# Reordered opening of a transformer block on eight cores: maxima, moments, loads, and 82 unused matmuls

## The chip, the cores and the metric

The kernel runs on all 8 NeuronCores of one Trainium2 chip; each core computes its own query rows and none talks to another. The metric is the device time in microseconds of the slowest core, as the median of several executions. The engines of a core are TensorE (PE, matmuls, with the weight loads as PEld), VectorE (DVE), ScalarE (ACT), GpSimd (POOL) and SyncE (SP), whose queue issues every DMA here. Each runs its own instructions strictly in the order in which they were written and waits on semaphores for the others.

## What is computed

For x of shape (8, 1024, 512), float32, with 16 heads of 32:

```python
h = layernorm(x)
q, k, v = split(h @ in_proj_weight.T)          # per head
x = x + softmax(causal(q @ k.T / sqrt(32))) @ v @ out_proj_weight.T
y = layernorm(x)
# a gated recurrence over the batch axis (8 steps), state c starting from in_c
f, i = sigmoid(y_t @ wf.T + c @ uf.T + bf), sigmoid(y_t @ wi.T + c @ ui.T + bi)
g = tanh(y_t @ wc.T + c @ uc.T + bc)
c = f * c + i * g
out = x + tanh(y @ wo.T + c_final @ uo.T + bo)
```

## The kernel before

A core owns 128 of the 1024 query rows of each of the 8 batches (B), but computes keys and values of all tokens. Every float32 operand is split into two float16 parts (high and low), and a product is made of three passes of float16 matmuls (`three_pass`). Work is cut into 32 groups of four heads (n = 4 b + g, b the batch), and each group into eight units of 128 keys (u).

The order of all work is written out by hand in `timeline()`: a list of stages such as `("keys", n, half, part)`. Each engine's program is the same list, filtered to the stages in which it has a part (`run`). Moving a stage in the list so moves it in every engine's queue. The opening, ahead of the first scores, is: `first_loads`; four rounds of weights (`weight_tops`: VectorE takes the largest absolute value of a weight matrix; `weight_turn`: one small TensorE matmul spreads it over the partitions; `weight_split` and `weight_low`: scaling and splitting); the statistics of batch 0 (`token_stats`, `first_moments`), its normalisation and split (`first_normalise`, `first_high`, `first_low`), its turning by TensorE transposes (`first_turn`) and the copies of those out of PSUM (`first_copy`); then `keys(0, half)`, `queries(0)`, `keys(1, half)`, and a loop over t = 0 to 7 with the values of batch 0 (`values_in`, `values_low`).

In that loop also stand the row maxima of group 0, which the softmax subtracts: `max_chunk(0, k)` for k = 0 to 5, `max_parts(0)` (two tiny VectorE operations that split the maxima into `mparts`) and `max_rows(0)` (TensorE turns them, ScalarE copies them into `qs`; the first scores wait for that copy). And the loop holds the preparation of batch 1 (`SECOND_AT`): its moments are made by VectorE and GpSimd, stored by SyncE to DRAM (`token_moments`), read back spread over all partitions (`moments_in`), and then for each of four chunks of 128 features `center`, `scale`, `chunk_high`, `remainder`. Of batch 1, VectorE centers chunks 0 and 2, GpSimd chunks 1 and 3; chunks 2 and 3 lie in memory that holds a weight matrix before, so they are loaded late (`second_loads`, after `w_done` 2). The DMA part of stage `masks` waits for the masks to be made and loads the first two pieces of the feed-forward weights.

Behind the opening the groups follow one another. TensorE computes `scores`, the keys two groups ahead, the maxima one group ahead and the values of the next batch; VectorE masks, maximises and subtracts; ScalarE makes the exponentials; GpSimd their low parts. `keys_low(n, 1)` has twelve DMA issues on SyncE that stack the keys in `ks`; for n = 0 and n = 1 they are in the opening.

Names for the reading of rows: L848 is `weight_turn`, L783 the transposes, L772 the matmuls of `three_pass` (`ps<-xn,w_in` keys and queries, `ps<-w_in,xn` values), L889 `max_rows`, L873 and L879 `max_chunk` (L1474 and L1478 on VectorE), L906 and L908 `scores`, L924 `values`; on VectorE L1379 `weight_tops`, L1421 `center`, L1428 `scale`, L1452 `values_low`, L1447 `keys_low`, L1488 and L1489 `max_parts`, L1336 `token_stats`; on GpSimd L1195 makes `identb`, L1254 `weight_low`, L1271 `center`; on ScalarE L1049 `chunk_high`; on SyncE L623 the store of the moments, L631 the read, L646 the `ks` issues. In a name of the trace `ps<-xn,w_in` is output, then inputs.

Of the kernel before, what the change touches and what calls it, by code (L numbers as in the profile page):

```python
# [26 lines left out]
P = 128  # L27
# [5 lines left out]
EC = E // P  # L33
# [19 lines left out]
WORK, MAXB, SCB, PVB = 0, 3, 5, 7  # L53
# [10 lines left out]
ROUNDS = ((0, 1), (1, 2), (2, 3), (3, 5))  # L64
MADE_SELECT, MADE_FIRST, MADE_SHIFTS, MADE_ONES, MADE_ZEROS, MADE_ALL = 11, 12, (13, 15, 16), 14, 17, 18

# [62 lines left out]
def timeline():  # L129
# [3 lines left out]
    def add(*step):  # L133
        steps.append(step)
# [5 lines left out]
    def second_batch(at):  # L140

        for stage, e in SECOND_AT.get(at, ()):
            add(stage, *(1, e)[:1 if e is None else 2])

    def weights(r):
        add("weight_tops", r)
        add("weight_turn", r)
        add("weight_split", r)
# [4 lines left out]
    def first_tiles(half, *stages):  # L153
        for t in range(half * TT // 2, (half + 1) * TT // 2):
            for stage in stages:
                add(stage, t)

    weights(0)
    add("token_stats", 0, 0)
    add("token_stats", 0, 1)  # L160
# [12 lines left out]
    first_tiles(1, "first_turn", "first_copy")  # L173
    add("fill_ones", 0)
    weights(1)
    add("shift_rows", 1)
    keys(0, 1)
    add("keys_low", 0, 1)
    add("weight_low", 1)
    weights(2)  # L180
    add("queries", 0)
# [5 lines left out]
    add("masks")  # L187
    add("second_loads")
    add("weight_low", 2)
# [6 lines left out]
    for t in range(TT):  # L196
        if t:
            add("values_low", 0, t - 1)
        second_batch(t - TT)
        for part in range(2):  # L200
            add("values_in", 0, t, part)
        if t == TT - 1:
            add("max_rows", 0)
        if t == 0:
            add("token_stats", 1, 2)
            add("token_stats", 1, 3)
            add("token_moments", 1)
            add("moments_in", 1)
            add("keys_low", 1, 1)
            add("fill_probabilities")  # L210
        if t == 3:
            add("weight_split", 3)
            add("weight_low", 3)
        for k in FIRST_MAX_AT.get(t, ()):
            add("max_chunk", 0, k)
        if t == 6:
            add("max_parts", 0)
    add("values_low", 0, TT - 1)
# [133 lines left out]
def build(nc, a):  # L352
    with ExitStack() as ctx:
# [38 lines left out]
        identb = sb("identb", [P, P], BF16)  # L392
# [78 lines left out]
        ps = ctx.enter_context(nc.psum_tensor("ps", [P, 8, E], F32))  # L471
# [61 lines left out]
        def run(stages):  # L533
            for stage, *at in TIMELINE:
                if stage in stages:
                    stages[stage](*at)
# [17 lines left out]
        def _(sp):  # L554
# [102 lines left out]

            def masks():

                sp.wait_ge(masks_made, 2)  # L660
                load_piece(0)
                load_piece(1)
# [64 lines left out]
            def output(b):  # L727
# [5 lines left out]
                 "moments_in": moments_in, "load_chunk": load_chunk, "keys_low": keys_low,  # L733
                 "queries_stack": queries_stack, "masks": masks, "piece_top": piece_top, "piece_low": piece_low,
                 "heads_norm": heads_norm, "add_own": add_own,
# [5 lines left out]
        def _(pe):  # L741
# [44 lines left out]
            def xn_until(b, e, tiles=TT):  # L786

                if b:
                    pe.wait_ge(xn_done, chunk_index(b, e) + 1)
                else:  # L790
                    for s in range(2):
                        pe.wait_ge(first_turned[s], tiles // 2)

            def first_turn(t):
# [195 lines left out]
            def output_c():  # L990
# [3 lines left out]
                for e in range(EC):  # L994
# [5 lines left out]

            run({"weight_turn": weight_turn, "piece_turn": piece_turn, "first_turn": first_turn, "queries": queries, "keys": keys, "values_in": values_in, "max_chunk": max_chunk,
                 "max_rows": max_rows, "scores": scores, "values": values, "heads_turn": heads_turn,
# [677 lines left out]
```

## Time and profile before

| | |
|---|---|
| timed, 3 executions | 872.18, 876.88, 882.39 us; median 876.88 |
| the profiled execution | 883.24 us; span of its slowest core (core 2) 881.5 |
| spans of its eight cores | 861.0 to 881.5 us |
| mean granted TensorE clock of the cores | 0.949 to 0.964 of full |
| TensorE, VectorE, ScalarE, GpSimd busy on core 2 | 85%, 61%, 52%, 43% of the span |
| DMA on core 2 | 119.71 MB, mean 136 GB/s |

The page tells busy time of engines over the whole span; where a stretch stands still, the timelines of the engines tell who waited for whom. In a timeline row the bracket at the end is the idle time of that engine just before the row and what ended it. The duration of a row with xN covers N instructions. Which of TensorE's two clock levels (1.2 and 2.4 GHz) a stretch ran at is read from the granted clock (0.5 or 1.0) and from the durations of matmuls of one size.

### The profile page before, as it was taken

To read this page: it belongs to the slowest core of one execution; us is meant where nothing else is said; L and a number is where in the kernel's file an instruction comes from. 1 tells how busy PE (TensorE), PEld (TensorE's weight loads), DVE (VectorE), ACT (ScalarE), POOL (GpSimd) and SP (SyncE) were. 2 spreads that over 40 slices of the span, in tenths; PEclk is the share of its full clock that TensorE was granted. 3 is DMA by queue.
4 is the path that set the end of the run, shared out by engine and by line. 5 is a ranking of instruction groups with operands and counts; after the bars stand their busy time and mean duration, and the time that the engine had idled before them with its cause. 6 is when DMAs were issued, how large, how long until landed. Compare 5 with 4: busy or idle time off the path is not lost.

```text
span 881.5 us, 21007 instructions; the slowest of 8 cores (861.0 to 881.5 us)
## 1 busy us (share of the span) xinstructions
PE 748.0 (85%) x8242; PEld 472.7 (54%) x8242; DVE 534.8 (61%) x1220; ACT 460.5 (52%) x940; POOL 380.2 (43%) x374
## 2 busy tenths in 40 slices
PE   1586979896899588989999998999969898999992
PEld 1252435453555254645555554555534568999991
DVE  6786947762876286668747866764634524344347
ACT  3323546553666265658757666865736653233223
POOL 5425626742765185457727745762323430000002
PEclk9979889998999699999999999999979999999997
DMA  8626265764468545656674655634554710300002
GB/s 255 199 66 192 59 183 140 180 156 139 106 172 181 125 109 166 162 183 170 211 220 113 195 139 166 192 106 125 188 170 131 238 56 14 122 2 2 2 3 96
DMA packets 74658, 119.71 MB, mean 136 GB/s; under 512 B 26176, under 2 KB 37440, under 8 KB 72512
## 3 DMA queue, kind: packets, MB, share of 16 engines
q1 hardware_dynamic: 74560, 118.37, 47.1%
q8 instruction: 66, 1.08, 0.6%
q14 instruction: 32, 0.26, 0.1%
HBM read 75.28 MB, written 14.74 MB: 102 GB/s over the span
## 4 chain that ended last, share of the span: by engine, by line
PE 47%; DVE 15%; SPq 12%; DMA 11%; issue 7%; POOL 5%; ACT 4%; DVEq 0%; ACTq 0%; POOLq 0%
PE ps L772 37%; SPq L646 9%; DMA piece<-in_w_ff 4%; PE ps L924 3%; PE ps L906 2%; PE ps L879 2%; DMA ks<-kstage 2%; POOL pt L1288 2%; DVE xt L1428 2%; DMA moments<-moments_dram 1%; DVE mparts L1489 1%; DVE kstage L1447 1%; POOL xn L1281 1%; DVE unmaxed L1474 1%; DMA moments_dram<-token_moments 1%
## 5 line engine op out<-in xcount | busy, mean ns | idle before, releaser
L1288 POOL TENSOR_TENSOR pt<-p,pt 128x512 f16<-128x512 f32 (+7 forms) x256 | 202.2, 798 | 285.9 <-ACT p L1101 285.5
L772 PE MATMUL ps<-xn,w_in 128*128 128x512 f16 (+1 forms) x1152 | 223.3, 342 | 2.0 <-DVE xn L1368 1.8
L1098 ACT ACTIVATE pt<-ps,exp_scale 128x512 f16<-128x512 f32 (+7 forms) x256 | 128.3, 501 | 143.9 <-PE ps L908 143.8
L772 PE MATMUL ps<-w_in,xn 128*128 128x512 f16 x768 | 191.4, 389 | 10.9 <-DVE kstage L1447 10.9
L1478 DVE CUSTOM_DVE_ANT_0 unmaxed<-ps,mask_q,mx_from 128x512 bf16<-128x512 f32 x128 | 95.1, 750 | 95.9 <-PE ps L879 94.0
L1101 ACT ACTIVATE p<-ps,exp_scale 128x512 f32<-128x512 f32 (+7 forms) x256 | 129.2, 505 | 14.7 <-POOL pt L1288 14.6
L772 PEld LDWEIGHTS ps<-xn,w_in 128*128 128x128 f16 x1152 | 92.3, 102 | 79.6 <-issue 18.2
L772 PEld LDWEIGHTS ps<-w_in,xn 128*128 128x128 f16 x768 | 73.5, 99 | 90.7 <-DVE kstage L1447 13.5
L924 PEld LDWEIGHTS ps<-v,pt 128*128 128x128 f16 x2048 | 93.2, 98 | 50.8 <-issue 6.3
L924 PE MATMUL ps<-v,pt 128*128 128x65 f16 x2048 | 105.3, 194 | 4.0 <-POOL pt L1288 3.9
L906 PE MATMUL ps<-qs,ks 128*128 128x128 f16 (+7 forms) x1024 | 79.3, 198 | 5.3 <-ACT qs L1084 3.9
L1447 DVE TENSOR_TENSOR kstage<-ps,kstage 128x512 f16<-128x512 f32 x64 | 43.9, 686 | 58.2 <-ACT kstage L1065 58.2
L1158 ACT ACTIVATE xs<-ps,gate_bias,gate_scale 128x128 f32<-128x128 f32 x96 | 36.9, 453 | 80.1 <-PE ps L772 80.1
L879 PE MATMUL ps<-ks,qs 96*128 96x512 f16 x128 | 49.7, 391 | 27.7 <-DVE mx_late L1474 26.3
L772 PE MATMUL ps<-v,xn 128*128 128x128 f16 x1152 | 68.4, 219 | 0.0
L772 PE MATMUL ps<-kstage,w_in 128*128 128x128 f16 x1152 | 68.2, 219 | 0.0
L772 PEld LDWEIGHTS ps<-v,xn 128*128 128x128 f16 x1152 | 65.3, 98 | 0.2
L772 PEld LDWEIGHTS ps<-kstage,w_in 128*128 128x128 f16 x1152 | 65.3, 98 | 0.2
L1271 POOL TENSOR_TENSOR xt<-xt,moments 128x1024 f32<-128x1024 f32 x25 | 59.8, 2392 | 12.1 <-DMA xt<-in_x_t 6.8
L906 PEld LDWEIGHTS ps<-qs,ks 128*128 128x128 f16 x1024 | 53.5, 98 | 20.5 <-ACT qs L1084 13.9
L1303 POOL TENSOR_TENSOR pt<-pt,xt 128x512 f32<-128x512 f32 x4 | 6.0, 1502 | 129.3 <-ACT xt L1174 129.3
L1078 ACT ACTIVATE v<-ps 128x512 f16<-128x512 f32 x64 | 39.1, 611 | 42.1 <-PE ps L772 41.5
(138 smaller groups left out, 973.4 us busy)
## 6 DMA issues: line engine op xcount, KB each, us to landing
ks<-kstage SPq DMA_DIRECT2D x384, 64.0 KB, 2.0
piece<-in_w_ff SPq DMA_DIRECT2D x64, 256.0 KB, 4.9
xt<-in_x_t SPq DMA_DIRECT2D x26, 512.0 KB, 5.2
xs<-in_x_nat SPq DMA_DIRECT2D x24, 512.0 KB, 6.9
ff_dram<-piece_parts SPq DMA_DIRECT2D x32, 256.0 KB, 4.1
moments<-moments_dram SPq DMA_DIRECT2D x7, 1024.0 KB, 7.1
pt<-in_x_nat SPq DMA_DIRECT2D x8, 512.0 KB, 8.9
xn<-ff_dram SPq DMA_DIRECT2D x4, 1024.0 KB, 10.3
```

What stands on the lines that cost most here:

```text
L646: sp.dma_start(ks_v[r * D:(r + 1) * D, n % K_SLOTS, h], kstage_v[h * D:(h + 1) * D, l]).then_inc(k_stacked, 16)
L772: last = nc.tensor.matmul(out, lhs(x, e), rhs(y, e), start=start and e == 0 and k == 0, stop=stop and e == EC - 1 and k == len(PASSES) - 1 ...
L879: nc.tensor.matmul(ps[:, MAXB + count % 2, :], qs[0:3 * D, b % 2, g, h, :], ks_v[0:3 * D, n % K_SLOTS, h, 0:HALF], start=True, stop=True). ...
L906: nc.tensor.matmul(bank[:, h, 0:NQ - u * OWN], ks_v[:, n % K_SLOTS, h, u * P:(u + 1) * P], qs[:, b % 2, g, h, u * OWN:NQ], start=h == 0, s ...
L924: last = nc.tensor.matmul(bank[:, h], pt_v[:, u, l, h, :], v_v[:, b % 2, u, g * HG + h, :], start=(u, h, l) == (0, 0, 0), stop=(u, h, l) = ...
L1078: nc.scalar.activation(v_v[:, b % 2, t, :, 0:D], work(use).rearrange("p (h d) -> p h d", h=H), ACT.Copy).then_inc(v_high, 1)
L1098: nc.scalar.activation(pt_v[:, u, 0, :, u * OWN:NQ], bank, ACT.Exp, scale=exp_scale[:, 0:1])
L1101: nc.scalar.activation(p32[:, count % 2, :, 0:columns], bank, ACT.Exp, scale=exp_scale[:, 0:1]).then_inc(exp_done, 1)
L1271: nc.gpsimd.tensor_tensor(chunk_at(b, e), chunk_at(b, e), moments_v[:, 0], ALU.subtract).then_inc(centered, 1)
L1288: nc.gpsimd.tensor_tensor(pt_v[:, u, 1, :, u * OWN:NQ], p32[:, count % 2, :, 0:NQ - u * OWN], pt_v[:, u, 0, :, u * OWN:NQ], ALU.subtract). ...
L1447: nc.vector.tensor_tensor(kstage_v[:, 1, cols], work(USE["keys", n, half]), kstage_v[:, 0, cols], ALU.subtract).then_inc(k_done, 1)
L1478: nc.vector.tensor_tensor_reduce(unmaxed[:, count % 2], ps[:, MAXB + count % 2, :], mask_q[:, 0:HALF], -1.0 / SHIFT_ROW, mx_from[:, h:h + ...
```

## The change

Five places in `timeline()` and one new TensorE stage:

- `keep_busy(count)`: TensorE waits until `identb` is made (`made` at 9) and then runs `count` matmuls of 512 columns from `identb` into the PSUM bank `PVB`, which nobody reads before the first `values` writes it anew. Twenty stand ahead of `weights(0)`, 32 behind it, 8 ahead of `weights(1)` and 22 ahead of `weights(2)`.
- `max_parts(0)` moves from the end of step t = 6 to the beginning of step t = 5, ahead of `center` and `scale` of batch 1's chunk 0 in VectorE's queue.
- `second_loads` (two chunks of batch 1, two pairs of token tiles of batch 2) moves from ahead of `keys(1, 0)` to step t = 0, behind `token_moments(1)`, `moments_in(1)` and `keys_low(1, 1)`.
- The DMA part of `masks` gets a name of its own, `first_pieces`, and goes behind `second_loads`. ScalarE's part of `masks` stays.

```diff
--- before.py
+++ after.py
@@ -62,7 +62,7 @@
 
 TOPS_AT, TOPS_SKIP, SPLITS_AT, SCALE_LATER = (1, 6, 7), ((1, 1), (2, 1)), (0, 6), 4
 ROUNDS = ((0, 1), (1, 2), (2, 3), (3, 5))
-MADE_SELECT, MADE_FIRST, MADE_SHIFTS, MADE_ONES, MADE_ZEROS, MADE_ALL = 11, 12, (13, 15, 16), 14, 17, 18
+MADE_BUSY, MADE_SELECT, MADE_FIRST, MADE_SHIFTS, MADE_ONES, MADE_ZEROS, MADE_ALL = 9, 11, 12, (13, 15, 16), 14, 17, 18
 
 MAX_AT = {2: (0, 1), 3: (2,), 4: (3,), 5: (4, 5)}
 FIRST_MAX_AT = {2: (0, 1), 3: (2, 3), 4: (4, 5)}
@@ -155,7 +155,9 @@
             for stage in stages:
                 add(stage, t)
 
+    add("keep_busy", 20)
     weights(0)
+    add("keep_busy", 32)
     add("token_stats", 0, 0)
     add("token_stats", 0, 1)
     add("first_moments", 0)
@@ -172,11 +174,13 @@
     add("keys_low", 0, 0)
     first_tiles(1, "first_turn", "first_copy")
     add("fill_ones", 0)
+    add("keep_busy", 8)
     weights(1)
     add("shift_rows", 1)
     keys(0, 1)
     add("keys_low", 0, 1)
     add("weight_low", 1)
+    add("keep_busy", 22)
     weights(2)
     add("queries", 0)
     add("weight_tops", 3)
@@ -185,7 +189,6 @@
     add("queries_stack", 0, 1)
     add("weight_turn", 3)
     add("masks")
-    add("second_loads")
     add("weight_low", 2)
     add("shift_rows", 2)
     keys(1, 0)
@@ -196,6 +199,8 @@
     for t in range(TT):
         if t:
             add("values_low", 0, t - 1)
+        if t == 5:
+            add("max_parts", 0)
         second_batch(t - TT)
         for part in range(2):
             add("values_in", 0, t, part)
@@ -207,14 +212,14 @@
             add("token_moments", 1)
             add("moments_in", 1)
             add("keys_low", 1, 1)
+            add("second_loads")
+            add("first_pieces")
             add("fill_probabilities")
         if t == 3:
             add("weight_split", 3)
             add("weight_low", 3)
         for k in FIRST_MAX_AT.get(t, ()):
             add("max_chunk", 0, k)
-        if t == 6:
-            add("max_parts", 0)
     add("values_low", 0, TT - 1)
 
     later = normalisation()
@@ -655,7 +660,7 @@
                         sp.dma_start(qs[r * D:(r + 1) * D, b % 2, :, h], qstage[h * D:(h + 1) * D, l]
                                      ).then_inc(q_stacked, 16)
 
-            def masks():
+            def first_pieces():
 
                 sp.wait_ge(masks_made, 2)
                 load_piece(0)
@@ -731,7 +736,7 @@
             run({"first_loads": first_loads, "first_low": first_low_, "weight_low": weight_low,
                  "second_loads": second_loads, "token_stats": token_stats, "token_moments": moments_out,
                  "moments_in": moments_in, "load_chunk": load_chunk, "keys_low": keys_low,
-                 "queries_stack": queries_stack, "masks": masks, "piece_top": piece_top, "piece_low": piece_low,
+                 "queries_stack": queries_stack, "first_pieces": first_pieces, "piece_top": piece_top, "piece_low": piece_low,
                  "heads_norm": heads_norm, "add_own": add_own,
                  "ln2_turn": ln2_turn, "load_ff": load_ff, "load_x2": load_x2, "output": output})
             sp.wait_ge(out_stored, 16 * B)
@@ -791,6 +796,13 @@
                     for s in range(2):
                         pe.wait_ge(first_turned[s], tiles // 2)
 
+            def keep_busy(count):
+
+                pe.wait_ge(made, MADE_BUSY)
+                for _ in range(count):
+                    nc.tensor.matmul(ps[:, PVB, :], identb[:, :], identb[:, :].unsqueeze(1).broadcast_to([P, EC, P]),
+                                     start=True, stop=True)
+
             def first_turn(t):
 
                 use = USE["first_turn", t]
@@ -998,7 +1010,7 @@
                                       True, True, (e,))
                 last.then_inc(work_ready, 1)
 
-            run({"weight_turn": weight_turn, "piece_turn": piece_turn, "first_turn": first_turn, "queries": queries, "keys": keys, "values_in": values_in, "max_chunk": max_chunk,
+            run({"keep_busy": keep_busy, "weight_turn": weight_turn, "piece_turn": piece_turn, "first_turn": first_turn, "queries": queries, "keys": keys, "values_in": values_in, "max_chunk": max_chunk,
                  "max_rows": max_rows, "scores": scores, "values": values, "heads_turn": heads_turn,
                  "ln2_turn": ln2_turn, "project_out": project_out, "gate_x": gate_x, "gate_c": gate_c,
                  "output_x": output_x, "output_c": output_c})
```

## Rows read from the trace of the kernel before

**Rows 1.** Page, part 1, all engines: busy us (share of span) xinstructions

```profile
PE 748.0 (85%) x8242; PEld 472.7 (54%) x8242; DVE 534.8 (61%) x1220; ACT 460.5 (52%) x940; POOL 380.2 (43%) x374
```

**Rows 2.** Timeline of TensorE, core 2: start, us, instructions [idle before <-releaser]

```profile
9.96 0.26 PE L848 MATMUL ps<-identb,top 128*128 128x128 bf16 x1 [9.96 <-DVE top L1379]
18.34 1.01 PE L783 MATMUL ps<-ident,v 128*128 128x128 f16 x8 [8.12 <-POOL v L1245]
...
27.43 5.28 PE L772 MATMUL ps<-xn,w_in 128*128 128x512 f16 x12 [1.77 <-DVE xn L1368]
...
34.13 1.09 PE L783 MATMUL ps<-ident,v 128*128 128x128 f16 x16 [0.20 <-DVE kstage L1447]
...
38.51 2.75 PE L772 MATMUL ps<-xn,w_in 128*128 128x512 f16 x12
47.50 0.26 PE L848 MATMUL ps<-identb,top 128*128 128x128 bf16 x1 [6.24 <-DVE top L1379]
47.91 5.28 PE L772 MATMUL ps<-xn,w_in 128*128 128x128 f16 x48
...
53.19 5.61 PE L772 MATMUL ps<-xn,w_in 128*128 128x512 f16 x24
...
88.50 0.27 PE L889 MATMUL ps<-ident,mparts 128*32 128x128 f16 x1 [7.45 <-DVE mparts L1489]
88.81 2.72 PE L772 MATMUL ps<-xn,w_in 128*128 128x512 f16 x6
91.32 0.63 PE L906 MATMUL ps<-qs,ks 128*128 128x128 f16 x4
...
100.42 0.39 PE L879 MATMUL ps<-ks,qs 96*128 96x512 f16 x1 [1.66 <-DVE mx_late L1474]
...
108.02 2.84 PE L772 MATMUL ps<-xn,w_in 128*128 128x128 f16 x48
```

**Rows 3.** Timeline of TensorE on core 0: `keys(0,1)`

```profile
38.39 4.44 PE L772 MATMUL ps<-xn,w_in 128*128 128x512 f16 x12
```

**Rows 4.** Timeline of GpSimd, core 2

```profile
3.00 0.30 POOL L1195 TENSOR_SCALAR_AFFINE_SELECT identb<-identb 128x128 bf16<-128x128 bf16 x1
...
74.37 4.07 POOL L1254 TENSOR_TENSOR w_o<-v,w_o 128x2048 f16<-128x2048 f32 x1 [5.69 <-ACT w_o L1019]
81.67 3.38 POOL L1271 TENSOR_TENSOR xt<-xt,moments 128x1024 f32<-128x1024 f32 x1 [3.22 <-DMA moments<-moments_dram]
```

**Rows 5.** Timeline of VectorE, core 2

```profile
51.09 0.15 DVE L1379 TENSOR_REDUCE top<-c_start 128x1 f32<-128x4 f32 x1
...
76.56 0.69 DVE L1452 TENSOR_TENSOR v<-ps,v 128x512 f16<-128x512 f32 x1 [1.04 <-ACT v L1078]
81.63 1.23 DVE L1421 TENSOR_TENSOR xt<-xt,moments 128x1024 f32<-128x1024 f32 x1 [4.38 <-DMA moments<-moments_dram]
82.89 3.25 DVE L1428 TENSOR_TENSOR xt<-xt,moments 128x1024 f32<-128x1024 f32 x1
...
86.23 2.12 DVE L1489 TENSOR_TENSOR mparts<-mxall,mparts 128x4 f16<-128x4 f32 x1
...
98.48 0.68 DVE L1447 TENSOR_TENSOR kstage<-ps,kstage 128x512 f16<-128x512 f32 x1
...
120.89 1.28 DVE L1336 BATCH_NORM_STATS2 stats<-xs 128x6 f32<-128x512 f32 x2 [8.33 <-DMA xs<-in_x_nat]
```

**Rows 6.** Timeline of ScalarE, core 2

```profile
86.17 1.06 ACT L1049 ACTIVATE xn<-xt 128x1024 f16<-128x1024 f32 x1 [7.05 <-DVE xt L1428]
```

**Rows 7.** Timeline of SyncE's DMA issues, core 2; us is the time of issuing

```profile
65.78 0.45 SPq L623 DMA_DIRECT2D moments_dram<-token_moments  x1
75.39 0.33 SPq L631 DMA_DIRECT2D moments<-moments_dram  x1
75.76 7.53 SPq L646 DMA_DIRECT2D ks<-kstage  x12
```

**Rows 8.** Tile moments_dram, core 2: the time of its transfers

```profile
DMA to landing us min/median/max: 1.6/6.4/9.6
```

## Prediction

> **What bounds the kernel now.** I read the page first, then the timelines of TensorE, VectorE, GpSimd, ScalarE and the DMA queue over the first 130 us, then the same stretch on other cores. The page is to show that TensorE is the busiest engine over the whole span [rows 1]; the change touches only the opening, so the question is what the opening costs and whether what is won there is still there at the end.
>
> The TensorE timeline shows two things. First, its level of clock is visible in the durations: twelve 512-column matmuls take 5.28 us at 27.43 (440 ns each, the 1.2 GHz level) and 2.75 us at 38.51 (229 ns, the 2.4 GHz level) [rows 2]. In this trace the granted clock is put down as full from the start, but the first long matmuls run at the low level, so durations are what to read there. The level is low again at 47.91 (48 matmuls of 128 columns in 5.28 us, against 2.84 at 108.02) after 6.24 us of idleness, and again at 88.81 after 7.45 us; after the 48 matmuls it is high (24 in 5.61 at 53.19) [rows 2]. Second, the engine stands still from 81.05 to 88.50, and what ends that is VectorE's `mparts` [rows 2], though nothing in `mparts` is long: VectorE stood 4.38 us before its `center` at 81.63, waiting for the moments of batch 1, and only then did `center`, `scale` (3.25 us) and the 2.12 us of `mparts` in order [rows 5]. ScalarE is in the same line: its `chunk_high` at 86.17 waited for that `scale` [rows 6], and the copy of the maxima comes behind it. The moments are late because of the queue: SyncE issues their store at 65.78, behind six loads, and can issue the read only at 75.39, 9.6 us later; the shortest such store in the trace took 1.6 us [rows 7, 8]. From 81.63 on VectorE is the engine that leads: TensorE waits for it again at 100.42 [rows 2].
>
> **The change part by part, on the profiled core (883.24 us, span 881.5; the three timed runs have a median of 876.88, so this one lies 0.7% above it, and differences are carried over in us).**
>
> *The 20 unused matmuls ahead of `weight_turn(0)`.* They may start when identb is made, at 3.30 [rows 4]. All at the low level they would take 20 x 0.44 = 8.8 us and end at 12.1; if the level rises after r us of them, 4.6 + 0.48 r. The rise came within the 5.7 us between 47.50 and 53.19 [rows 2]; r = 5.7 gives 7.3 us and an end at 10.6. `weight_turn(0)` was issued at 9.96, and VectorE, in order, waits for it, so with it the statistics and all that follows. Bounds: 0 and +2.1 us. I take **+0.4**, between the 0.65 of r = 5.7 and nothing, with which a rise before 4.4 us would end.
>
> *The 32 behind it.* At the high level 32 x 0.229 = 7.3 us, from about 10.7 to 18.0; the first tile comes at 18.34 [rows 2], so it is covered by the wait for the tiles. At the low level they would take 14.1 us and end near 26.5: that is a rival below. What they could win is that `keys(0,0)` at 27.43 runs at the high level (5.28 to 2.75). Bounds: 0 and -2.5. Between 18.0 and 27.43 TensorE has only the short transposes of four tiles, eight in a row, and on core 0 some 3 us with one small matmul in them, behind such transposes, were enough to lose the level: its `keys(0,1)` took 4.44 us where core 2's took 2.75 [rows 2, 3]. I take **0**. The Trainium skill, TensorE: Matmul & The Clock Gate, Part 4, says that transposes in TensorE's own mode do not count as busy for the clock. By that rule the level is gone by 27.43 and the gain is 0; by the rows of core 2, where 38.51 is still high after transposes and a gap, up to 2.5 could stand. It bears on the chance of the second rival only.
>
> *The 8 ahead of `weight_turn(1)`.* 1.8 us at the high level, in the 3.3 us between the end of the transposes at 35.22 and `keys(0,1)` at 38.51, in which only the matmul of `weight_turn(1)` stands [rows 2]; 3.5 us at the low one, +0.4. Core 2 had the high level there already: **0** on it, up to -1.7 on a core like core 0.
>
> *The 22 ahead of `weight_turn(2)`.* 5.0 us in the 6.24 of idleness [rows 2]. `queries(0)` then runs at the high level, 2.84 instead of 5.28. What comes next is late before all of that is won: `weight_turn(3)` needs VectorE's last maximum, which ends at 51.24 [rows 5], so `keys(1,0)` can start at 51.6 instead of 53.19. **-1.6**; bounds 0 (level not kept) and -2.4.
>
> Up to here -1.2: TensorE's stretch of keys and values, which has no idle time of note, ends at 79.9 instead of 81.05, and VectorE's and ScalarE's parts in it move with it.
>
> *Loads behind the moments (`second_loads`, `first_pieces`).* Six issues (two pieces, two chunks, two pairs of tokens, 2.5 MB) leave SyncE's queue ahead of the store of the moments and go behind the twelve `ks` issues of `keys_low(1,1)`. The store is issued at 65.78 - 1.2 = 64.6 and lands after 1.6 us (nothing large before it) to 9.6 us (as now) [rows 7, 8]; the read of it took 6.2 us, so the moments are there between 72.4 and 80.4 instead of 81.6. I take the lower end, since the loads were what lay before it. VectorE reaches `center(1,0)` behind `values_low(0,5)`, which starts at 76.56 now: 77.25 - 1.2 = 76.0 [rows 5]. So moments at 72.4 are early enough by 3.6 us and the new start of `center` is 76.0, not 81.63: 5.6 us, in which the 1.2 above is contained. GpSimd is free for its own `center` at 78.44 - 1.2 = 77.2 [rows 4], so the overlap that makes `scale` 3.25 long stays. The moved chunks: the twelve `ks` issues take 7.5 us [rows 7], behind the read at about 66.5, so the chunks are issued at about 74; GpSimd wants its second one at 77.2 + 3.4 = 80.6 [rows 4], 6 us later. The pieces and tokens are first read some 8 us after that or later. I cost this at nothing; if the chunks land late, a rival has it.
>
> *`max_parts(0)` ahead of `center`.* Its two operations leave the stretch in which GpSimd works beside VectorE, where the second took 2.12 us [rows 5], and go to a place where VectorE had over a microsecond of idleness. The line from `center` to `keys_low(2,0)` is 98.48 - 81.63 = 16.85 us [rows 5]; without the 2.2 us of `max_parts` it is 14.65. TensorE does `max_rows` at once after the last values, and the part of `keys(2,0)` that now runs cold for 2.72 us between the maxima and the first scores [rows 2] is done before ScalarE has copied the maxima: `center` 76.0 + 1.2 + 3.25 for `scale` + 1.06 for `chunk_high` [rows 5, 6] + two copies of 0.6 gives first scores at 82.8 instead of 91.32. But VectorE leads from there: it reaches `keys_low(2,0)` at 76.0 + 14.65 = 90.65 instead of 98.48, and TensorE's wait that ended at 100.42 ends some 7.8 us earlier, longer by what the scores came sooner.
>
> **Sum:** 5.6 + 2.2 = **7.8 us**. Behind it SyncE's `ks` issues and the loads of tokens that VectorE waits for at 120.89 (8.33 us of idleness [rows 5]) follow VectorE's `keys_low`, so the stall stays as long and moves forward; nothing later waits for a fixed time. 883.24 - 7.8 = 875.4 for such an execution, and 876.88 - 7.8 = **869.1** against the median, 0.9% faster.
>
> **The rivals.**
> - *More is won.* `keys(0,0)` keeps the high level, or the slowest core is one like core 0, which also gains up to 1.7 us in `keys(0,1)` [rows 3]. For it: core 2's level outlived the transposes and the gap ahead of 38.51 [rows 2]. Against it: the sparse transposes, and VectorE, which has its own work beside `keys(0,0)`. 7.8 + 2 = 9.8 us: 867.1.
> - *A new wait takes the place of the old.* The store of the moments takes its 9.6 us again, because its small pieces were slow and not the queue, or the moved chunks become what `center` waits for. `center` starts at 80.4 instead of 76.0, so 3.4 us are left: 873.5. Against it: 1.6 us in the same trace [rows 8].
> - *The gain is given back.* The wait for tokens at 120.89 grows by what came earlier, if those loads hang on something that has not moved: 876.9. Against it: they sit behind `ks` issues that have moved.
> - *Slower: the fillers run at the low level.* 52 of them stand in the two first runs. If the level does not rise, `weight_turn(0)` waits until 12.1 (+2.1), the first tile until 26.5 (+6 more), the 8 cost 0.4, and the 22 end at 50.9 and cost 3.4: 12.0 us lost against 5.6 - 1.2 + 2.2 = 6.6 won, 5.4 us slower: 882.3. It decides when the fillers cost more than 6.6, which is when the level has not risen before about half of the 32 are through. Against it: every unbroken run of matmuls in the opening reaches the high level within about 5.7 us.
>
> **How the numbers follow.** Forecast 0.52 (6 to 9 us won: 868 to 871); more won 0.24 (9 to 12: 865 to 868); new wait 0.12; given back 0.06; slower by fillers or otherwise 0.06. About 1% is what a measurement of this kernel can tell from no change. The first rival is nearly all beyond 1% (8.8 us), of the forecast a quarter: faster 0.38. Slower by over 1% needs more than the fillers' rival gives: 0.04. The rest, 0.58, is within 1%. The range leaves out little of either end, with some 3 us on each side for the spread of the timed runs (872.18 to 882.39): 862 to 877.
>
> **What would show it.** Right: a TensorE granted clock of full level from about 7 to 18 us, `weight_turn(0)` at 10.0 to 10.6, `queries(0)` in about 2.9 us, the moments read issued near 66, no idleness before `max_rows(0)`, the first scores near 83, and VectorE busy without a gap from about 76. Wrong: first transposes later than 19; `center` still waiting for the moments; GpSimd waiting for a chunk; or equal shifts at 100 us that shrink by 200 us.

## The result and the profile after

The changed kernel takes 872.51 us (median of 15 runs) against 879.54 for the kernel before (15 runs): ratio 0.9912, 95% interval 0.9885 to 0.994. The ratios here leave out the slow executions, four of the fifteen of the changed kernel, in which the cores of one die ran longer at a lower granted clock; so 0.9912 is not the quotient of the two medians (0.9920). Timed once more the changed kernel gave 0.993, interval 0.9904 to 0.9956. Forecast was 7.8 us of 876.88, 0.9911.

The page, its first line and part 1:

```profile
span 869.1 us, 21171 instructions; the slowest of 8 cores (856.8 to 869.1 us)
...
PE 761.1 (88%) x8324; PEld 476.2 (55%) x8324; DVE 536.6 (62%) x1220; ACT 461.6 (53%) x940; POOL 380.4 (44%) x374
```

TensorE on core 1, the slowest of this execution (start, us, instructions). L803 are the unused matmuls; L860, L788, L777, L901, L918, L891 are the L848, L783, L772, L889, L906, L879 of [rows 2]:

```profile
3.35 6.26 PE L803 MATMUL ps<-identb 128*128 128x512 bf16 x20 [3.35 <-POOL identb L1207]
10.33 0.22 PE L860 MATMUL ps<-identb,top 128*128 128x128 bf16 x1 [0.72 <-DVE top L1391]
10.39 7.07 PE L803 MATMUL ps<-identb 128*128 128x512 bf16 x32
18.67 0.61 PE L788 MATMUL ps<-ident,v 128*128 128x128 f16 x8 [1.21 <-POOL v L1257]
...
27.76 4.27 PE L777 MATMUL ps<-xn,w_in 128*128 128x512 f16 x12 [1.77 <-DVE xn L1380]
...
37.82 2.75 PE L777 MATMUL ps<-xn,w_in 128*128 128x512 f16 x12
40.40 4.91 PE L803 MATMUL ps<-identb 128*128 128x512 bf16 x22
...
47.04 2.84 PE L777 MATMUL ps<-xn,w_in 128*128 128x128 f16 x48
...
79.13 0.24 PE L901 MATMUL ps<-ident,mparts 128*32 128x128 f16 x1
79.31 1.75 PE L777 MATMUL ps<-xn,w_in 128*128 128x512 f16 x6
84.87 0.44 PE L918 MATMUL ps<-qs,ks 128*128 128x128 f16 x4 [3.81 <-ACT qs L1096]
...
85.17 2.56 PE L777 MATMUL ps<-xn,w_in 128*128 128x512 f16 x6
...
94.47 0.39 PE L891 MATMUL ps<-ks,qs 96*128 96x512 f16 x1 [1.79 <-DVE mx_late L1486]
```

The first twenty fillers take 6.26 us, which is the low level turning into the high one on the way, and the 32 take 7.07 us, all high. `keys(0,0)` at 27.76 still takes 4.27 us; `keys(0,1)` 2.75 and `queries(0)` 2.84. There is no idle time before `max_rows(0)` at 79.13 (7.45 us in [rows 2]). In its place stand 3.81 us before the first scores, and behind them the low level is back: six matmuls in 2.56 us at 85.17, for 1.75 at 79.31. Core 5, with 1.04 us of such idleness, runs its six in 1.46. The granted clock inside the idle time and behind it (us, length, then busy us of PE, PEld, DVE, ACT, POOL, then PEclk, DMA share, GB/s):

```profile
82.00:84.00 2.00, 0.00 (x0) 0.00 (x0) 2.00 (x3) 1.36 (x2) 0.23 (x1) 0.81 0.02 9
86.00:88.00 2.00, 2.00 (x11) 0.94 (x9) 1.97 (x2) 1.83 (x4) 1.60 (x2) 0.50 0.00 0
```

VectorE answers to [rows 5]:

```profile
73.11 2.85 DVE L1501 TENSOR_TENSOR mparts<-mxall,mparts 128x4 f16<-128x4 f32 x1
75.87 0.68 DVE L1464 TENSOR_TENSOR v<-ps,v 128x512 f16<-128x512 f32 x1
76.47 2.85 DVE L1433 TENSOR_TENSOR xt<-xt,moments 128x1024 f32<-128x1024 f32 x1
79.36 3.25 DVE L1440 TENSOR_TENSOR xt<-xt,moments 128x1024 f32<-128x1024 f32 x1
...
101.68 0.17 DVE L1501 TENSOR_TENSOR mparts<-mxall,mparts 128x4 f16<-128x4 f32 x1
...
114.57 1.29 DVE L1348 BATCH_NORM_STATS2 stats<-xs 128x6 f32<-128x512 f32 x2 [7.96 <-DMA xs<-in_x_nat]
```

`center` starts at 76.47 (81.63 before) with nothing to wait for. But `mparts` at 73.11 takes 2.85 us, more than the 2.12 it took before, though the same operation takes 0.17 us for the next group (101.68); and `center` takes 2.85 instead of 1.23. GpSimd shows why ([rows 4] before):

```profile
71.86 4.07 POOL L1266 TENSOR_TENSOR w_o<-v,w_o 128x2048 f16<-128x2048 f32 x1 [6.37 <-ACT w_o L1031]
75.89 2.35 POOL L1283 TENSOR_TENSOR xt<-xt,moments 128x1024 f32<-128x1024 f32 x1
```

Its `weight_low(3)` ends at 71.86 + 4.07 = 75.93, and `mparts` at 73.11 + 2.85 = 75.96; on every core of `after` and `again` (below) the two ends lie 0.02 to 0.03 us apart. Its `center` ends at 78.24, and VectorE's, at 79.32, is done 1.1 us after that, about what it took where it started first (1.23, [rows 5]). So these operations of VectorE don't slow down beside GpSimd's, they wait for its end. `values_low` at 75.87, one of whose two inputs is in PSUM, takes its 0.68 us beside GpSimd all the same. That is the exclusive lock on the shared port pair of which the Trainium skill tells (SBUF — State Buffer, "SBUF: two separate sides").

ScalarE, `chunk_high(1,0)`, then the copy of the last values (left out) and that of the maxima, in this order; and SyncE's issues ([rows 6, 7] before):

```profile
82.64 1.06 ACT L1061 ACTIVATE xn<-xt 128x1024 f16<-128x1024 f32 x1 [5.94 <-DVE xt L1440]
...
84.22 0.59 ACT L1096 ACTIVATE qs<-ps 32x512 f16<-32x512 f32 x1
```

```profile
62.06 0.39 SPq L628 DMA_DIRECT2D moments_dram<-token_moments  x1
63.67 0.33 SPq L636 DMA_DIRECT2D moments<-moments_dram  x1
64.05 7.38 SPq L651 DMA_DIRECT2D ks<-kstage  x12
71.47 1.07 SPq L578 DMA_DIRECT2D v<-in_x_t  x2
```

The store of the moments is done within 1.61 us of its issue; before it was 9.6 us. What TensorE waits for until 84.87 is ScalarE, which waits for VectorE's `scale` ahead of its copy of the maxima.

To compare kernels I take the mean over the eight cores of the start of four TensorE rows in each profile (us): `weight_turn(3)`, the first scores, and two waits for VectorE: the one that ended at 100.42 [rows 2] and the same one a group of heads later, behind VectorE's stall for tokens [rows 5]:

| kernel | weight_turn(3) | first scores | first wait ends | second wait ends |
|---|---|---|---|---|
| before, profile shown | 52.73 | 90.67 | 99.76 | 124.67 |
| control (before again) | 52.67 | 90.39 | 99.50 | 124.05 |
| after | 51.11 | 84.77 | 95.16 | 120.54 |
| again (after again) | 50.77 | 84.18 | 94.51 | 119.56 |
| order_only | 52.49 | 85.82 | 96.45 | 121.11 |
| loads_only | 52.50 | 85.96 | 96.45 | 121.49 |
| parts_only | 52.55 | 88.09 | 99.25 | 123.93 |
| fill_only | 51.08 | 88.88 | 98.03 | 123.24 |
| fill_first | 52.81 | 86.14 | 96.69 | 121.19 |
| fill_last | 50.44 | 83.57 | 93.95 | 119.22 |
| rows_early | 50.67 | 79.93 | 94.38 | 119.34 |
| wlow_early | 51.12 | 80.95 | 92.57 | 117.63 |
| best | 50.03 | 79.27 | 91.18 | 115.81 |

Each kernel has one profile here, the kernel before and the changed one two. Those two differ at the first wait by 0.26 us (before) and 0.65 us (after), and at `weight_turn(3)` by 0.06 and 0.34, so a difference of some 0.6 us or less between two kernels at these rows tells nothing.

### The profile page after: what moved, and what is told of

The parts are those of the page before. It is cut to its first block, busy times and chain, and to the rows that moved or that the text cites. A ratio compares the mean times of both kernels' runs of the same rounds, so it can differ in the third digit from the quotient of the medians.

```text
span 869.1 us, 21171 instructions; the slowest of 8 cores (856.8 to 869.1 us)
## 1 busy us (share of the span) xinstructions
PE 761.1 (88%) x8324; PEld 476.2 (55%) x8324; DVE 536.6 (62%) x1220; ACT 461.6 (53%) x940; POOL 380.4 (44%) x374
## 3 DMA queue, kind: packets, MB, share of 16 engines
q8 instruction: 66, 1.08, 0.5%
## 4 chain that ended last, share of the span: by engine, by line
PE 52%; DVE 16%; SPq 8%; issue 8%; DMA 7%; POOL 5%; ACT 4%; DVEq 0%; ACTq 0%; POOLq 0%
PE ps L777 41%; SPq L651 7%; PE ps L936 3%; DMA piece<-in_w_ff 3%; PE ps L891 2%; PE ps L918 2%; DVE mparts L1501 2%; POOL pt L1300 2%; POOL xn L1293 1%; PE ps L885 1%; DVE xt L1440 1%; DVE v L1464 1%; DMA xs<-in_x_nat 1%; DMA xt<-in_x_t 1%; DVE kstage L1459 1%
## 5 line engine op out<-in xcount | busy, mean ns | idle before, releaser
L777 PE MATMUL ps<-xn,w_in 128*128 128x512 f16 (+1 forms) x1152 | 216.7, 334 | 1.9 <-DVE xn L1380 1.8
L777 PE MATMUL ps<-w_in,xn 128*128 128x512 f16 x768 | 192.9, 391 | 11.2 <-DVE kstage L1459 11.2
L777 PEld LDWEIGHTS ps<-xn,w_in 128*128 128x128 f16 x1152 | 89.1, 99 | 77.4 <-issue 15.0
L777 PEld LDWEIGHTS ps<-w_in,xn 128*128 128x128 f16 x768 | 73.8, 99 | 91.5 <-DVE kstage L1459 13.2
L918 PE MATMUL ps<-qs,ks 128*128 128x128 f16 (+7 forms) x1024 | 78.8, 197 | 9.9 <-ACT qs L1096 8.4
L891 PE MATMUL ps<-ks,qs 96*128 96x512 f16 x128 | 49.5, 389 | 23.3 <-DVE mx_late L1486 21.6
L777 PE MATMUL ps<-v,xn 128*128 128x128 f16 x1152 | 68.4, 219 | 0.0
L777 PE MATMUL ps<-kstage,w_in 128*128 128x128 f16 x1152 | 68.2, 219 | 0.0
L918 PEld LDWEIGHTS ps<-qs,ks 128*128 128x128 f16 x1024 | 53.0, 98 | 24.9 <-ACT qs L1096 18.9
L777 PEld LDWEIGHTS ps<-v,xn 128*128 128x128 f16 x1152 | 65.4, 98 | 0.2
L777 PEld LDWEIGHTS ps<-kstage,w_in 128*128 128x128 f16 x1152 | 65.3, 98 | 0.2
```

Source lines behind the costliest of these rows:

```text
L777: last = nc.tensor.matmul(out, lhs(x, e), rhs(y, e), start=start and e == 0 and k == 0, stop=stop and e == EC - 1 and k == len(PASSES) - 1 ...
L891: nc.tensor.matmul(ps[:, MAXB + count % 2, :], qs[0:3 * D, b % 2, g, h, :], ks_v[0:3 * D, n % K_SLOTS, h, 0:HALF], start=True, stop=True). ...
L918: nc.tensor.matmul(bank[:, h, 0:NQ - u * OWN], ks_v[:, n % K_SLOTS, h, u * P:(u + 1) * P], qs[:, b % 2, g, h, u * OWN:NQ], start=h == 0, s ...
```

## The experiments

**Theory 1** was the prediction's sum: fillers 1.2 us, loads 4.4, `max_parts` 2.2. **Theory 2**: the clock carries the gain and the order little. Four kernels take the change apart.

**order_only** (fillers out):

```diff
-    add("keep_busy", 20)
-    add("keep_busy", 32)
-    add("keep_busy", 8)
-    add("keep_busy", 22)
```

> The changed kernel without its 82 unused matmuls: only the moves of max_parts, of the loads and of the pieces. Theory 1 (the order of the work carries the gain, as the prediction has it): 6.6 of the 7.8 us remain, ratio to the kernel before 0.9925; no idle time before max_rows(0), the wait for VectorE that ended at 99.5 us in the mean of the cores ends near 95 to 96. Theory 2 (the clock carries it): about 2 us remain, ratio 0.998.

Measured: 0.9983 (0.9955 to 1.0012), medians 875.84 and 877.24. The first wait ends at 96.45, 3.1 us ahead of the control. More than the 2 us of theory 2, less than half of the 6.6 of theory 1, and 0.45 us later than the 95 to 96 that was expected at that row; in the timed runs no difference from no change.

**fill_only** (the kernel before with the four `keep_busy` lines):

> The kernel before with the 82 unused matmuls alone. Theory 1: 1.2 us faster, ratio 0.9986; queries(0) in 2.84 us, keys(1,0) about 1.7 us earlier, and the wait for the moments as long as before. Theory 2: the fillers carry the gain, 5 us or more, ratio 0.994 or less. If they delay the first tiles or weight_turn(0): slower, ratio over 1.

Measured: 0.9968 (0.9943 to 0.9994). `keys(0,1)` takes 2.75 us on all cores (2.75 to 4.44 in the control, mean 4.13), `queries(0)` 2.84 (mean 4.59), the first wait ends 1.5 us ahead of the control. That is theory 1's row within 0.3 us; the timed gain, 0.06% to 0.57%, includes it and reaches higher.

**loads_only** (fillers out, `max_parts(0)` back at t = 6):

> The kernel before with the six loads moved behind the moments alone. Theory 1: the moments come some 9 us earlier, center starts where values_low(0,5) ends, about 4.4 us faster, ratio 0.995. Rival: the moved chunks come late in their turn and GpSimd waits for one before its second center: 2 us or less, ratio 0.998 or more.

Measured: 0.9966 (0.9933 to 0.9999), the first wait 3.05 us ahead of the control instead of 4.4. `center` does start behind `values_low(0,5)`, in the mean of the cores at 76.64, 4.07 us ahead of the control (80.71). But the stretch from there to the end of the first wait is 1.02 us longer (19.81 for 18.79), and on some cores the moved chunk is late. VectorE and GpSimd on core 2:

```profile
76.47 2.36 DVE L1429 TENSOR_TENSOR xt<-xt,moments 128x1024 f32<-128x1024 f32 x1
```

```profile
73.67 4.07 POOL L1262 TENSOR_TENSOR w_o<-v,w_o 128x2048 f16<-128x2048 f32 x1 [5.67 <-ACT w_o L1027]
77.70 3.32 POOL L1279 TENSOR_TENSOR xt<-xt,moments 128x1024 f32<-128x1024 f32 x1
83.58 2.73 POOL L1279 TENSOR_TENSOR v<-v,moments 128x1024 f32<-128x1024 f32 x1 [2.56 <-DMA v<-in_x_t]
```

`center` now begins beside `weight_low(3)`, which ends at 77.74, and is done 1.09 us behind that: 2.36 us for 1.23. GpSimd's second `center` stands 2.56 us for the chunk. Such a wait stands on four of the eight cores here (2.08 to 2.56 us), in `after` (1.46 to 2.17) and in `again` (1.04 to 2.94), and the prediction had named it as a sign of being wrong. It costs little at the first wait: from VectorE's `center` to there, the cores with it take 19.92 to 19.93 us here and the others 19.27 to 19.93; in `after` it is 17.53 to 17.54 with it and 17.99 to 18.00 without. So the rival's mechanism is there, and not at the size that it was given.

**parts_only** (fillers out, loads and pieces back):

> The kernel before with max_parts(0) moved alone. Theory 1: max_parts leaves the line from center to keys_low(2,0), 2.2 us faster, ratio 0.9975. Rival: it takes as long in its new place, beside GpSimd's weight_low(3), and center or scale take longer in turn, since GpSimd works beside them from the same moment on: less than 1 us, ratio 0.999 to 1.000.

Measured: 0.9978 (0.9947 to 1.0009), which tells nothing by itself; the first wait ends 0.25 us ahead of the control, though TensorE is at the first scores 2.3 us earlier. VectorE on core 2, then the kernel before's second `center` of VectorE (chunk 2), also on core 2:

```profile
74.21 2.85 DVE L1497 TENSOR_TENSOR mparts<-mxall,mparts 128x4 f16<-128x4 f32 x1
...
81.77 1.23 DVE L1429 TENSOR_TENSOR xt<-xt,moments 128x1024 f32<-128x1024 f32 x1 [4.11 <-DMA moments<-moments_dram]
...
89.48 3.14 DVE L1429 TENSOR_TENSOR v<-v,moments 128x1024 f32<-128x1024 f32 x1
```

```profile
91.42 1.21 DVE L1421 TENSOR_TENSOR v<-v,moments 128x1024 f32<-128x1024 f32 x1
```

The 2.85 us of `mparts` lie in idle time here, since `center` waits for the moments anyway. Yet the stretch from `center` to the end of the first wait is only 0.87 us shorter than in the control (17.93 for 18.79), not 2.2: `max_parts` is gone from it, but the second `center` takes 3.14 to 3.15 us on all cores, for 1.21 to 1.22: it meets an operation of GpSimd that runs from 88.44 to 91.54 on this core, and is done 1.08 us behind that. (`center` itself starts 0.6 us later than in the control, since the moments come later; no run shows why.) With the loads moved too (order_only against loads_only) that stretch is 1.80 us shorter, but `center` starts 1.80 us later (78.44, 76.64), because VectorE has too little idle time left to hide the 2.85 us of `mparts`: the difference at the first wait is 0.00. The rival holds in both its halves: most of the time of `max_parts` was moved, not won.

**control** and **again** (both kernels unchanged, in one call):

> The kernel before, unchanged, as a second execution with a profile beside the others of this call: ratio 1.000. Its timeline shows how far one profiled execution of the same program lies from another at the same row. If the profile shown ahead of the prediction was drawn slow, its wait for VectorE that ended at 99.5 us in the mean of the cores ends earlier here, and its last groups of keys come 3 us or more earlier than there.

> The changed kernel, unchanged, on the same chip as the control: ratio 0.991 again (0.9885 to 0.994). Theory of the prediction: the wait for VectorE behind the first scores ends 7.8 us earlier than in the control; rival, from the first look: 4 us or less earlier, because max_parts and center take 2.85 us each beside GpSimd.

Measured: control 1.0012 (0.9982 to 1.0042), again 0.993. The first waits end at 99.50 and 94.51: 5.0 us, not 7.8. Of these, 4.17 us are the earlier start of `center` (76.54 for 80.71) and 0.82 the shorter stretch behind it (17.97 for 18.79). At the start of the last `max_rows` the mean of the cores is 699.1 us in the profile shown before and 3.4 us less in the control, while at the first scores they agree within 0.3: that profile lost time in its later part that the change has nothing to do with. `again` keeps what it won: 5.0 us ahead of the control at the first wait, 4.5 at the second, 5.6 at the last `max_rows`; `after` is 3.5 us ahead of it there.

**wlow_early**:

```diff
-        if t == 3:
+        if t == 2:
             add("weight_split", 3)
             add("weight_low", 3)
```

> The changed kernel with weight_split(3) and weight_low(3) one step earlier (t = 2 instead of t = 3), so that GpSimd is done with weight_low(3) when VectorE comes to max_parts. Theory: max_parts is long only because GpSimd is at work beside it; its second operation takes about 0.2 us instead of 2.85, center starts about 2.7 us earlier and the wait for VectorE ends 2.5 to 4 us earlier than in the changed kernel; ratio 0.988. Rival: the time lost goes to another operation of VectorE beside GpSimd, or ScalarE's 4 us of scaling now hold up the copies of the values: within 0.5 us of the changed kernel, ratio 0.991.

Measured: 0.9907 (0.9879 to 0.9935), median 870.29 beside 872.07 of again; the timed intervals of `after`, `again`, wlow_early and rows_early overlap and don't tell them apart. The first wait ends 1.9 us earlier than in again and 2.6 earlier than in `after`, with a `weight_turn(3)` that came 0.35 later than in again. VectorE and GpSimd on core 3:

```profile
71.71 2.27 DVE L1501 TENSOR_TENSOR mparts<-mxall,mparts 128x4 f16<-128x4 f32 x1
...
74.50 1.21 DVE L1433 TENSOR_TENSOR xt<-xt,moments 128x1024 f32<-128x1024 f32 x1
```

```profile
67.59 4.07 POOL L1266 TENSOR_TENSOR w_o<-v,w_o 128x2048 f16<-128x2048 f32 x1 [3.12 <-ACT w_o L1031]
71.62 2.34 POOL L1283 TENSOR_TENSOR xt<-xt,moments 128x1024 f32<-128x1024 f32 x1
```

`weight_low(3)` is over before `mparts` now, yet `mparts` takes 2.27 us: it meets the next operation, GpSimd's `center`, and both end at 73.96 to 73.98. `center` of VectorE in turn takes 1.21 instead of 2.85, on all eight cores. So both are partly right: the wait went on to another operation, and still some 2 us were won, since only one operation of VectorE now waits where two did.

**rows_early** (batch 1's steps of t = 7, ScalarE's `chunk_high(1,0)` among them, behind the maxima):

```diff
-        second_batch(t - TT)
+        if t < TT - 1:
+            second_batch(t - TT)
...
         if t == TT - 1:
             add("max_rows", 0)
+            second_batch(-1)
```

> The changed kernel with the steps of batch 1 of t = 7 (chunk_high(1,0) on ScalarE among them) behind values_in(0,7) and max_rows(0), so that ScalarE copies the maxima without waiting for scale(1,0). Theory: the first scores come some 3 us earlier, but VectorE leads from there and the wait for it ends within 0.5 us of where it did; ratio 0.991, as the changed kernel. Rival: the maxima's copy was what held the line, 2 to 3 us faster than the changed kernel, ratio 0.988.

Measured: 0.9912 (0.9883 to 0.9941). On core 4, TensorE:

```profile
79.54 0.23 PE L903 MATMUL ps<-ident,mparts 128*32 128x128 f16 x1
...
81.01 0.39 PE L920 MATMUL ps<-qs,ks 128*128 128x128 f16 x4
...
95.08 0.61 PE L893 MATMUL ps<-ks,qs 96*128 96x512 f16 x1 [7.10 <-DVE mx_late L1488]
```

The scores follow `max_rows` without a pause and come 4.3 us earlier in the mean than in again; the first wait ends at 94.38 against 94.51. All of it turned into waiting for VectorE, 7.10 us in the last row, for 1.50 on the same core of again. VectorE leads there, as the prediction said.

**fill_first** and **fill_last** (each leaves out two of the four `keep_busy` lines):

> The changed kernel with only the first 52 unused matmuls (20 and 32); the 8 and the 22 are left out. Theory (the prediction): they delay weight_turn(0) by some 0.5 us and the high level is gone again before keys(0,0), so keys(0,0) takes 4.2 to 5.3 us, queries(0) 4.1 to 5.3 us again; 0 to 0.5 us slower than the same order without any (order_only). Rival: the first 52 carry the fillers' gain: as fast as the changed kernel.

> The changed kernel with only the last 30 unused matmuls (8 and 22); the 20 and the 32 are left out. Theory: these carry the whole gain of the fillers, keys(0,1) in 2.75 and queries(0) in 2.84 us on every core, weight_turn(0) near 9.5 instead of 10.1 us; as fast as the changed kernel or 0.5 us faster, ratio 0.990 to 0.992. Rival: without the first 52 the high level comes later, and the 8 run at the low one and delay weight_turn(1): 1 us or more slower.

Measured: fill_first 0.9941 (0.9908 to 0.9973), fill_last 0.9933 (0.9889 to 0.9977). The timed intervals overlap, so the rows decide. fill_first on core 7, `keys(0,0)`, `keys(0,1)` and `queries(0)`:

```profile
27.79 5.15 PE L775 MATMUL ps<-xn,w_in 128*128 128x512 f16 x12 [1.77 <-DVE xn L1378]
...
38.72 4.44 PE L775 MATMUL ps<-xn,w_in 128*128 128x512 f16 x12
...
49.49 4.57 PE L775 MATMUL ps<-xn,w_in 128*128 128x128 f16 x48
```

All three at the low level for most or all of their time, as in the kernel before, and `weight_turn(3)` in the mean at 52.81, 0.3 us behind order_only, its first wait 0.2 behind. fill_last has `keys(0,1)` in 2.75 and `queries(0)` in 2.84 us on all cores, `weight_turn(0)` at 9.47 instead of 9.93, and its first wait ends 2.5 us ahead of order_only and 0.6 ahead of again, the last no more than two profiles of one kernel differ. The last 30 fillers carry the gain at these rows; the first 52 don't, in this number.

**fill_over** (64 instead of 32):

> The changed kernel with 64 instead of 32 unused matmuls behind weight_turn(0): at the high level they end near 24.3 us, some 6 us after the first tile is ready, and one after another with the transposes they keep the level up to keys(0,0). Theory of the slower rival: what the fillers take beyond their cover is lost, 3 us or more slower than the changed kernel. Rival: TensorE waits for VectorE's copies until 27.4 us anyway, so only about 1 us is lost and up to 2.5 us come back in keys(0,0), which takes 2.75 us: within 1 us of the changed kernel.

Measured: 0.9962 (0.992 to 1.0005), unclear. TensorE on core 0:

```profile
10.49 13.98 PE L803 MATMUL ps<-identb 128*128 128x512 bf16 x64
24.30 1.50 PE L788 MATMUL ps<-ident,v 128*128 128x128 f16 x24
26.03 0.62 PE L788 MATMUL ps<-ident,v 128*128 128x128 f16 x8 [0.22 <-ACT xn L1053]
27.87 2.75 PE L777 MATMUL ps<-xn,w_in 128*128 128x512 f16 x12 [1.23 <-DVE xn L1380]
```

The fillers end at 24.5, over 5 us past the time at which the first tile was ready, and nothing is late in the opening: `keys(0,0)` starts at 27.87 and takes 2.75 us on every core. The granted clock tells what the first 52 lack (us, busy us of the engines, PEclk). fill_over, core 0:

```profile
18.00:24.00 6.00, 6.00 (x29) 2.73 (x28) 6.00 (x3) 1.03 (x2) 6.00 (x3) 1.00 0.90 298
24.00:28.00 4.00, 2.55 (x36) 2.00 (x34) 3.73 (x10) 1.94 (x2) 1.60 (x3) 1.00 0.98 252
```

again, core 0:

```profile
18.00:24.00 6.00, 1.66 (x24) 1.37 (x24) 6.00 (x3) 2.66 (x4) 6.00 (x3) 0.83 0.93 303
24.00:28.00 4.00, 1.45 (x10) 0.97 (x11) 3.73 (x10) 0.00 (x0) 1.29 (x3) 0.50 0.93 243
```

The transposes of the first tiles don't hold the level once the fillers are over (0.83, then 0.50); with fillers up to 24.5 it is still there at `keys(0,0)`. Cores 0 to 5 have their first wait's end at 94.0 in the mean, the same cores of again at 94.4, which is no difference; cores 6 and 7 took 3.31 us for `queries(0)`, at a granted clock of 0.79 and 0.81 between 36 and 50 us, and are left out of that. At the last `max_rows` the lead is gone: 699.3 us in the mean of all cores and 697.9 in that of cores 0 to 5, for 695.7 in the control. What took it was not looked into, and whether the version gains in time was not settled.

**best** (wlow_early, rows_early, and 0, 52, 8, 22 for the fillers):

> The changed kernel with what the runs so far speak for: weight_split(3) and weight_low(3) at t = 2 (wlow_early), batch 1's steps of t = 7 behind max_rows(0) (rows_early), and of the unused matmuls none ahead of weight_turn(0), 52 behind it, then the 8 and the 22. Theory: weight_turn(0) waits for nothing (near 9.5 us), keys(0,0) takes 2.75 us, and the wait for VectorE ends 3 us or more earlier than in the changed kernel (94.5 us in the mean of the cores); ratio to the kernel before 0.986 to 0.989. Rival: the edits win the same time, since VectorE leads: as wlow_early alone, 0.990.

Measured: 0.9774 (0.9685 to 0.9863), median 865.48. The kernel before took 888.12 on that chip, more than on any other, so the ratio is to be read with care; but 865.48 is also below every median of the other kernels, and the first wait ends at 91.18, 8.3 us ahead of the control and 3.3 ahead of again. On core 7:

```profile
9.48 0.26 PE L861 MATMUL ps<-identb,top 128*128 128x128 bf16 x1 [9.48 <-DVE top L1392]
9.54 13.71 PE L804 MATMUL ps<-identb 128*128 128x512 bf16 x52
...
26.97 2.75 PE L778 MATMUL ps<-xn,w_in 128*128 128x512 f16 x12 [1.53 <-DVE xn L1381]
```

`weight_turn(0)` no longer waits for fillers. But `keys(0,0)`, expected in 2.75 us, takes that on this core alone and 4.30 to 4.44 on the others. When the 52 are over, 21.9 to 24.2 us, doesn't decide it alone: on core 3, at 24.2, it took 4.44. What does was not tested. The wait ends earlier than with any single edit; on core 1 two of VectorE's `scale` operations took 1.22 us, where one beside GpSimd takes 3.25 [rows 5]. Which edit brings what beyond the 1.9 us of wlow_early was not tried.

## Why the prediction was right, and where it was not

The time lies where it was forecast, 0.9912 against 0.9911, and in the second timing 0.993. But the sum behind it was too large at the row where it was made. The first wait for VectorE ends 4.3 to 5.0 us earlier than in the control, not 7.8, and the timed gain of 7.7 us has an interval that reaches down to 5.3; the second timing gives 6.1 us (3.9 to 8.4). What lies between the 5 us of that row and the 7.7 timed no run explains. The agreement to the fourth digit is luck.

What failed in common to the two large terms is one neighbour that was put at nothing: GpSimd's `weight_low(3)`. The prediction has it end at 77.2 and VectorE's `center` start at 76.0, and so had the overlap in its own numbers.

- *The 20 fillers, +0.4 (0 to 2.1).* `weight_turn(0)` follows VectorE's maximum after 0.14 to 0.15 us without them, after 0.77 (after) and 0.54 us (again) in the mean of the cores with them, at most 1.82: +0.4 to +0.6. Right.
- *`keys(0,0)`, 0.* 4.92 and 4.79 us in the mean, 4.92 in the control. Right: the level falls in the stretch of the transposes. Whether by their kind or by their being sparse, which bears on the rival "more is won" (the first of its list, though called the second there), no run here separates; in fill_over 32 of them, close together, stand between the fillers and `keys(0,0)`, and it has the high level.
- *The 8, 0 on the profiled core.* Right for core 2, but it was the odd one: the other seven cores needed 4.08 to 4.44 us for `keys(0,1)`. The prediction had taken core 0 for a special case and put it among the rivals.
- *The 22, -1.6.* `weight_turn(3)` comes 1.6 us (fill_only) to 1.9 us (again) ahead of the control. Fillers together: 1.5 us by fill_only, 1.9 by again against order_only, for 1.2 forecast.
- *Loads behind the moments, 4.4 beside the fillers' 1.2.* The read was issued at 63.67 (forecast near 66), `center` began at 76.47 (76.0). The term was mis-sized: 3.05 us in loads_only. `center` starts 4.07 us earlier there and 1.02 are lost behind it, since it now begins beside `weight_low(3)` and waits for it, 2.36 for 1.23. The start of 81.63, from which the 5.6 was counted, was also late for that kernel: the mean of the cores is 80.97 in that profile and 80.71 in the control. The late chunk, put at nothing, came on half of the cores and cost little.
- *`max_parts` out of the line, 2.2 us.* The step that failed. The prediction read 2.12 us for an operation on 128 x 4 elements as the price of one place and took it to be gone in the other, because VectorE had idle time there; but `mparts` alone takes 0.17 us, and the rest was waiting for GpSimd. `weight_low(3)` stood beside the new place, in a row quoted for another purpose [rows 4], and in the old place the next long operation took over the waiting (`center` of chunk 2, 3.14 for 1.21). The term measured 0.87 us in the stretch behind `center` and 0.25 at the first wait in parts_only, and 0.00 there in order_only over loads_only.
- *First scores at 82.8.* They came at 84.2 to 84.8; `mparts` and `center` are the difference. rows_early shows that it cost nothing at the next wait.
- *Nothing is given back.* The wait for tokens is as long (7.96 us at 114.57 for 8.33) and comes earlier, and again is 4.5 us ahead of the control behind it and 5.6 at the last `max_rows`, `after` 3.5. Right for this kernel, as far as single profiles go: the lead of fill_last over the control shrinks from 5.5 us at the first wait to 1.4 at the last `max_rows`, and that of fill_over turns round.

## What to carry to other kernels

Where two engines wait for each other as VectorE and GpSimd do here, an operation's length in the trace can be mostly its neighbour's: compare it with the same operation elsewhere in the trace, and before moving it look at what the other engine does in the new place and in the old one. Unused matmuls paid here where they ended shortly before long matmuls that were awaited (the last 30), and gained nothing where sparse transposes stood between (the first 52); the level has to be held up to the matmuls that need it. And a leading engine turns every saving on the others into waiting, so work out each term at its next row, not at the one where it is made.

## What the runs showed that I had not expected

Between 10.49 and 24.47 us TensorE can be full of unused work, 5 us past the readiness of the first tile, without any row of the opening being late: `keys(0,0)` waits for VectorE's copies until 26.5 to 28.2 us. And two profiles of one kernel differ at the last `max_rows` by 3.4 us (before) and 2.1 us (after) in the mean of the cores, as much as most single terms of this sum, while in the first 100 us they agree within 0.3 and 0.7.
